# Graph attention layer: the residual of the attention turned back once and seeded by ScalarE, instead of two identity products a tile

**Profile.** The page is one execution under the profiler, slowest core; times in us unless marked ns, Lnnn a source line. Parts: engine busy times, 40 slices in busy tenths (PEclk is TensorE's granted clock), DMA queues, the critical chain, the costliest instruction groups (busy, mean ns, idle before and its releaser), DMA issues.

```text
span 363.5 us, 5249 instructions
## 1 busy us (share of the span) xinstructions
PE 322.0 (89%) x1622; PEld 271.7 (75%) x1622; DVE 287.3 (79%) x678; ACT 169.9 (47%) x407; POOL 222.3 (61%) x287
## 2 busy tenths in 40 slices
PE   2999997548568499999999999999999999999983
PEld 1698886427456388888888888888888888888873
DVE  5977879299989997899989989998998858724010
ACT  3999954611423355344726543571633425434210
POOL 6674017777777777777777777777776777201000
PEclk9999999967999879999999999999999999999999
DMA  8996959697788567668776887774565657101001
GB/s 236 280 244 253 236 195 349 199 269 233 197 245 206 159 153 221 149 179 200 201 193 157 229 206 198 182 215 125 157 184 156 168 137 227 44 2 58 2 29 33
DMA packets 29878, 64.58 MB, mean 178 GB/s; under 512 B 4491, under 2 KB 15015, under 8 KB 29848
## 3 DMA queue, kind: packets, MB, share of 16 engines
q0 software_dynamic: 16416, 48.22, 50.4%
q1 hardware_dynamic: 13408, 15.99, 13.2%
q10 hardware_dynamic: 24, 0.01, 0.0%
HBM read 72.63 MB, written 6.29 MB: 217 GB/s over the span
## 4 chain that ended last, share of the span: by engine, by line
PE 55%; DVE 26%; issue 7%; DMA 5%; POOL 3%; ACT 2%; DVEq 0%; POOLq 0%; ACTq 0%
PE wide L1513 12%; PE lines L1469 12%; PE turned L1527 11%; DVE logits L1112 7%; DVE near L1101 5%; PE lines L1344 4%; PE turned L1345 4%; PE turned L1490 3%; PE small L1391 2%; PE turned L1487 2%; DMA near<-kv_saved,far_index 2%; DMA near<-kv_saved,index 2%; DVE values L1130 2%; POOL near L540 2%; DVE top L944 1%
## 5 line engine op out<-in xcount | busy, mean ns | idle before, releaser
L540 POOL DMA_INDIRECT near<-kv_saved,index x160 | 161.8, 1012 | 51.6 <-issue 49.5
L1469 PE MATMUL lines<-values,ident 128*128 128x264 f32 x320 | 75.9, 393 | 7.3 <-DVE values L1130 6.0
L1469 PEld LDWEIGHTS lines<-values,ident 128*128 128x128 f32 x320 | 61.3, 194 | 18.5 <-issue 8.2
L1513 PE MATMUL wide<-yT,w 128*128 128x256 f32 x256 | 61.0, 389 | 0.0
L1527 PE MATMUL turned<-w,hidden 128*128 128x256 f32 x256 | 58.5, 382 | 1.4 <-DVE result L1153 1.4
L1101 DVE TENSOR_TENSOR near<-near,lines 128x2560 f32<-128x2560 f32 x16 | 45.0, 2814 | 13.8 <-DMA near<-kv_saved,index 13.8
L1527 PEld LDWEIGHTS turned<-w,hidden 128*128 128x128 f32 x256 | 47.5, 190 | 9.2 <-DVE result L1153 3.4
L1513 PEld LDWEIGHTS wide<-yT,w 128*128 128x128 f32 x256 | 48.8, 195 | 6.3
L1130 DVE TENSOR_TENSOR values<-near,small 128x2816 f32<-128x2816 f32 x16 | 49.4, 3085 | 3.1 <-ACT small L716 3.1
L1112 DVE TENSOR_REDUCE logits<-near 128x88 f32<-128x2816 f32 x16 | 49.3, 3080 | 0.0
L729 ACT ACTIVATE context<-lines,sums_inverse 128x32 f32<-128x32 f32 x128 | 24.5, 307 | 37.4 <-DVE sums_inverse L1137 37.4
(11 more groups left out here) (148 smaller groups left out, 510.1 us busy)
## 6 DMA issues: line engine op xcount, KB each, us to landing
adjacency<-in_adj POOLq DMA_DIRECT2D x16, 512.0 KB, 7.6
kv_saved<-kv_out SPq DMA_DIRECT2D x3, 1024.0 KB, 6.3
near<-kv_saved,index POOLq DMA_INDIRECT x160, 3.8
ht<-in_L_gnn_h_target SPq DMA_DIRECT2D x4, 512.0 KB, 18.1
w<-in_L_gnn_W SPq DMA_DIRECT2D x2, 1024.0 KB, 8.8
xr<-in_x SPq DMA_DIRECT2D x8, 256.0 KB, 4.9
out<-result SPq DMA_DIRECT2D x8, 256.0 KB, 3.5
xs<-in_x SPq DMA_DIRECT2D x3, 512.0 KB, 6.3
```

The source lines that it names most:

```text
L540: pool.indirect_dma_start(out=near[:, n % RING, s, :], out_offset=None, in_=kv_saved, in_offset=bass.IndirectOffsetOnAxis(ap=ids.bitcast(U ...
L1469: pe.matmul(acc, ident[:], values[:, s, :], start=(s == 0), stop=False)
L1513: mm = pe.matmul(wide[:, f % 2, half * 2 * P:(half + 1) * 2 * P], w1[:, d, fs], yT[:, e % 2, d, :], start=(d == 0), stop=(d == DC - 1))
```

**Timings so far.**

| what | value |
|---|---|
| time, median of 3 runs | 365.14 us (363.66 to 366.06) |
| the profiled execution | 365.13 us, span 363.5 us |
| busy: PE / DVE / POOL / ACT | 322.0 / 287.3 / 222.3 / 169.9 us |
| PE busy from 200 to 240 us | 39.78 of 40 us |
| DVE busy from 90 to 105 us | 14.79 of 15 us |
| ACT copy of 128x512 out of a PSUM bank, with GELU (L753) | 607 ns, mean of 32 |

**Task.**

```python
h  = maximum(layernorm(x), 0)                       # x: 2048 x 256
hs = layer_norm(h, ln1_scale, ln1_bias)
ht = layer_norm(h_target, ln1_scale, ln1_bias)
q  = (ht @ Wq + bq) / sqrt(32)                      # 8 heads of 32
k, v = hs @ Wk + bk, hs @ Wv + bv
logits = where(adj != 0, q . k, -1e30)              # sparse: a few neighbours a row
ctx = softmax(logits) @ v
ht  = ht + ctx @ Wo + bo                            # the residual of the attention
ht  = layer_norm(ht, ln2_scale, ln2_bias)
out = x + ht + gelu(ht @ W1) @ W2                   # W1: 256 x 1024
```

**Modification.**

`ht` (rows on the partitions) becomes the tensor that lives through the loop, and `ht2` the one whose space is used again later. All 16 tiles of `ht2` are turned back by products with the identity, a pair of tiles (512 columns of the bank `wide`) at a time, and ScalarE copies each bank into `ht`: four pairs before the loop, four in its first two rounds. In the loop ScalarE copies a tile of `ht` into the bank of `attend`, after the copy of the context; a small product of constants in that bank comes ahead of it. `attend` keeps only the two products with `Wo`.

```diff
+            def keep_rows(e):                                   # ScalarE
+                act.wait_ge(restored, e + 1)
+                nc.scalar.copy(ht[:, pair_of(e), :].rearrange("p t d -> p (t d)"), wide[:, e % 2, :]).then_inc(rows_kept, 1)
...
             square(5)
+            for e in range(KEPT_FIRST):                         # KEPT_FIRST = 4
+                keep_rows(e)
...
+            def seed_residual(n):
+                act.wait_ge(context_out, n + 1)
+                nc.scalar.copy(attended_ps, ht[:, n, :]).then_inc(seeded, 1)
...
                     copy_context(n - 1)
+                    seed_residual(n - 1)
...
                     weights_to_sum(n)
+                for k in kept_in(n):                            # pairs 4 and 5 in round 0, 6 and 7 in round 1
+                    keep_rows(k)
...
+            def restore_rows(e):                                # TensorE
+                pe.wait_ge(t_affine, DC * NCH)
+                if e >= 2:
+                    pe.wait_ge(rows_kept, e - 1)
+                for t in range(2):
+                    n = 2 * e + t
+                    for d in range(DC):
+                        mm = pe.matmul(wide[:, e % 2, t * D + d * P:t * D + (d + 1) * P], ht2[:, d, n * P:(n + 1) * P],
+                                       ident[:], start=True, stop=True)
+                mm.then_inc(restored, 1)
...
             put_in_words(2)
+            for e in range(KEPT_FIRST):
+                restore_rows(e)
...
             def turn_context(n):
...
-                    mm = pe.transpose(context_ps[:, d * P:(d + 1) * P], context[:, d * P:(d + 1) * P], ident[:])
-                mm.then_inc(context_turned, 1)
+                    pe.transpose(context_ps[:, d * P:(d + 1) * P], context[:, d * P:(d + 1) * P], ident[:])
+
+                pe.matmul(attended_ps, powers[:, 0, :], powers[:, 0:2, :], start=True, stop=False).then_inc(context_turned, 1)
 
             def attend(n):
                 pe.wait_ge(context_out, n + 1)
-                for d in range(DC):
-                    pe.matmul(attended_ps[:, d * P:(d + 1) * P], ht2[:, d, n * P:(n + 1) * P], ident[:],
-                              start=(d == 0), stop=False)
+                pe.wait_ge(seeded, n + 1)
                 for d in range(DC):
                     mm = pe.matmul(attended_ps, context_T[:, d, :], wo[:, d, :], start=False, stop=(d == DC - 1))
```

More of the change, by code:

```diff
@@ L125, in graph_attention @@
         w2 = sb("w2", [P, FC, D], F32)
-        ht2 = sb("ht2", [P, DC, S], F32)
+        ht = sb("ht", [P, ST, D], F32)
         q_rows = sb("q_rows", [P, ST, D], F32)
@@ L167, in graph_attention @@
             with ExitStack() as targets:
-                ht = sb("ht", [P, ST, D], F32, targets)
+                ht2 = sb("ht2", [P, DC, S], F32, targets)
         with ExitStack() as early:
@@ L182, in graph_attention @@
             slow_qT = sb("slow_qT", [P, GROUPS, P], F32, slow)
-            slow_ht = sb("slow_ht", [P, DC, P], F32, slow)
+            slow_ht = sb("slow_ht", [P, D], F32, slow)
             slow_adj = sb("slow_adj", [P, 2, S // 2], BF16, slow)
@@ L257, in graph_attention @@
         divided = sem("divided")
+        restored = sem("restored")
+        rows_kept = sem("rows_kept")
         context_turned = sem("context_turned")
+        seeded = sem("seeded")
         context_out = sem("context_out")
@@ L379, in finished_in, with kept_in @@
             return pair_in(n, 6)
+        KEPT_FIRST = 4
+        def kept_in(n):
+            return range(KEPT_FIRST + 2 * n, min(KEPT_FIRST + 2 * n + 2, NP))
         FIRST_SQUARES = 5
@@ L436, in _ @@
                                  ).then_inc(slow_q_in, 16)
-                    sp.dma_start(slow_ht[:], ht2[:, :, bass.ds(j * P, P)]).then_inc(slow_q_in, 16)
+                    sp.dma_start(slow_ht[:], ht[:, bass.ds(j, 1), :].rearrange("p o d -> p (o d)")).then_inc(slow_q_in, 16)
                     sp.dma_start(slow_x[:], x_rows[:, bass.ds(j, 1), :].rearrange("p o d -> p (o d)")
@@ L805, in _ @@
                     copy_context(m - 1)
+                    seed_residual(m - 1)
                 if m < ST:
                     weights_to_sum(m)
+                for k in kept_in(m):
+                    keep_rows(k)
                 if e is not None:
@@ L1270, in _ @@
                     dve.wait_ge(slow_attended, j + 1)
-                    nc.vector.tensor_copy(y_, small[:, 0, 0:D]).then_inc(slow_mixed, 1)
+                    dve.wait_ge(slow_q_in, j * 32 + 32)
+                    nc.vector.tensor_tensor(y_, small[:, 0, 0:D], slow_ht[:], ALU.add).then_inc(slow_mixed, 1)
                     dve.wait_ge(slow_mixed, base + 1)
@@ L1547, in _ @@
                     sum_up(n)
+                for k in kept_in(n):
+                    restore_rows(k)
                 c = normed_in(n)
@@ L1626, in _ @@
                     for d in range(DC):
-                        pe.matmul(small[:, 0, d * P:(d + 1) * P], slow_ht[:, d, :], ident[:], start=(d == 0), stop=False)
-                    for d in range(DC):
                         mm = pe.matmul(small[:, 0, 0:D], slow_context[:, d, :], wo[:, d, :],
-                                       start=False, stop=(d == DC - 1))
+                                       start=(d == 0), stop=(d == DC - 1))
                     mm.then_inc(slow_attended, 1)
```

**After the run.** The kernel now needs 1.1% more time.

The kernel after takes 369.26 us (367.66 to 370.14) beside 365.1 us of the kernel before, a ratio of 1.0114 with a 95% interval of 1.0094 to 1.0134: slower by about 4.1 us. Its profiled execution took 369.33 us, with a span of 367.6 us (365.13 and 363.5 us before).

The account below looks back on a forecast made before the run. TensorE was taken to bound the loop from about 130 us on, with VectorE busy almost without a gap from 71 to 126 us. The terms 365.14 + 0.5 + 0.5 gave about 366.1 us; predicted 366.0 us, range 362.3 to 368.3.

Parts of the forecast that it names:

- Pairs 4 to 7 fall into idle time of both engines: In the loop's first two rounds: turning back and copying the last four pairs costs nothing on TensorE or ScalarE.
- a wait of VectorE of 0.7 us: At the first tile's exponentials: VectorE waits about 0.7 us for ScalarE, part of which a later gather wait may absorb.
- The copies ahead of the loop: Before the first exponentials: first bank ready near 77.2 us, four copies of about 0.6 us end near 79.8.
- the sum had 0.5 us for it: Forecast total, 365.14 + 0.5 + 0.5 = about 366.1 us; one 0.5 us stands for the copies ahead of the loop.
- TensorE bounds the loop: In the loop from about 130 us on: TensorE is the limit; from 71 to 126 us VectorE is busy almost without gap.
- the start after a wait: In each tile's chain on TensorE: 0.27 of the identity products' 0.71 us, which the products with Wo now pay.
- the strongest way to the other side: In the loop: weights load during the seed, saving 0.27 us a tile, some 4 us, giving 361.5 us; over 1% faster: 0.10.

**Why the prediction was wrong.**

**The main cause.** The kernel became 1.1% slower because the copies that turn the residual into rows were put into ScalarE's order ahead of work that the loop was waiting for. With the same copies and the same products, and only the first four copies moved behind the first tile's exponentials and the last two behind the copy of y and the square of the second round, the kernel took 365.2 us, a ratio of 1.0010 (0.9987 to 1.0033) to the kernel before, in place of 1.0114. With only the copies of the second round moved, the ratio was 1.0031: that place is worth about 3.0 us of the 4.1 us.

**"Pairs 4 to 7 fall into idle time of both engines": the step that failed.** The prediction gave the copies of the last four pairs no cost, as both engines had idle time where they were put. Before the division of the second tile ScalarE had been idle for 7.9 us, and TensorE for 3.2 us behind the sum of that tile. But ScalarE runs in order, and its copies of pairs 6 and 7 wait for TensorE, which turns these pairs back behind the sum of the second tile. While ScalarE waits 9.93 us for that, the copy of y and the square of the adjacency (2.01 us with its reading) stand behind, and then the division of the second tile behind all of them. The product that the copy of y reads was done at 99.4 us, and the copy ran at 109.67 us. The square ran at 109.93 us, and at 96.98 us before. The division could have begun near 108.3 us, and began at 111.84. So the exponentials of the third tile came late, VectorE waited 2.30 us for them, and the third tile's weighing product (VectorE's product of the gathered rows with the exponentials) began at 114.99 us, and at 111.22 us before. The Trainium skill ("TensorE: Matmul & The Clock Gate", in "Architectural detail: the array is 16× 32×32, not 1× 128×128") says that ScalarE's and VectorE's queues are strictly first in, first out. The trace agrees: nothing on ScalarE overtook the copy that waited 9.93 us.

**Why a delay of a few us at the start was kept to the end.** The prediction saw a wait of VectorE of 0.7 us and let a later wait for a gather absorb part of it. Part of a delay can be made up before the third tile: with the turning back and its copies alone added to the kernel before, VectorE was 3.0 us late at the second weighing product and 2.0 us at the third. Behind that it is not: the kernel after was 3.8 us late at the third product and 3.5 to 4.5 us at the following ones. VectorE's own work stands behind that product, and so do its moments of the first pair, which GpSimd needs before its next gathers. GpSimd waited 4.49 us for them, and 0.96 us before; with both groups of copies moved it waited under 0.1 us. From 164 us on every pair takes 32.4 us in both kernels, so the 4.1 us are never made up. Whether GpSimd or VectorE carries the delay is not separated by a run.

**The copies ahead of the loop were mis-sized.** The prediction had VectorE wait 0.7 us; it waited 1.49 us, and the first weighing product began 1.7 us late. The prediction had the first bank ready about 0.9 us after TensorE began and then set the four copies one behind the other at 0.6 us each, as if the next banks were ready. But a pair is four products with the identity, in f32 with two records each, and the 32 records of the four pairs took 3.98 us, about 1 us a pair. So the copies, at 0.58 us each, waited for TensorE and came 0.9 to 1.0 us apart, and the last ended near 80.9 us in place of 79.8. This place is the smaller one, some 0.8 us by the ratios, which is within their spread; the sum had 0.5 us for it.

**The two halves of the change act on each other, which the prediction did not consider.** The turning back and its copies alone made a ratio of 1.0043, the changed loop alone 1.0018, together 1.0114. In the three kernels that still added the residual of the first tile by identity products, the sum of the second tile took 4.69 us; in the five that didn't, 6.22 to 7.71 us, by one execution of each. The granted clock from 100 to 104 us was 0.57 in the kernel after, with 0.50 (1.2 GHz) from 101 to 103 us and 1.00 (2.4 GHz) from 104 us on, and 1.00 throughout before. A slow sum alone costs nothing clear of the noise: with both groups of copies moved it took 6.22 us, at a ratio of 1.0010. With copies that wait for work behind that sum it lies on the path: giving the first tile alone its identity products back brought the ratio from 1.0114 to 1.0066, about 1.8 us, near the 6.26 - 4.69 = 1.57 us by which the sum was shorter; it began 3.2 us behind the weighing product of its tile in both, so the seed of that tile was not on the path. That the absence of the products is why the clock fell is argued from these eight kernels: the sum of the first tile, ahead of which the kernel after and this last one are alike, took 7.45 us in one and 6.26 us in the other, so the clock also differs between executions. The same page of the Trainium skill ("What's actually happening") says that TensorE is throttled by default and that activity releases it. The trace of the kernel after agrees in so far as the clock was back at 1.00 from 104 us on, behind the first products of the sum.

**"TensorE bounds the loop" was a wrong reading with a right conclusion.** In the loop the prediction set the start after a wait and the seed against the saved identity products and found no gain. That sum held: the seed and its hand-overs in place of the identity products leave 1.64 us where 1.63 us was, with the start after the wait paid again (1.10 us in place of 0.87 us), so the strongest way to the other side, weights loaded while the seed runs, did not come. But the limit was not TensorE, though it was busy 39.78 of 40 us: that no gain came was in part luck, as a shorter chain on TensorE would have brought none to the pace either. With no residual at all, neither identity products nor seed, a pair still took 32.39 us (32.44 before), and the whole kernel won 0.4%. What fits is GpSimd: it issues 22 gathers a pair, one about every 1.3 us, and in that run it waited for another engine at most 0.7 us at a time between 196 and 262 us. No run changed GpSimd's work alone, and VectorE was busy 38.2 of 40 us there, so this reading of the limit stays argued; that less work on TensorE does not quicken the loop is shown.

**The number.** 366.0 us with a range up to 368.3 us was given, and 369.26 us measured. The term that was missing from the sum is the copies of pairs 6 and 7, set at nothing and worth about 3.0 us by the ratios. The claim of idle time looked at how long the engines were idle and not at what stood behind the new copies.

**What to carry to other kernels.**

Idle time of an engine is free only for work whose inputs are ready when its turn comes: ask what a new instruction waits for, and what stands behind it in the same queue. Put side work behind the steps that other engines wait for, and see whether a delay reaches the engine that paces the loop, since there it is kept to the end. An engine that is busy 99% of a stretch need not be its limit; leaving its disputed work out altogether is a cheap way to find out.

**What the runs showed of the hardware.**

- The clock of a sum went with what stood in front of it and not with the length of the gaps, by one execution of each kernel. In the kernel before, 0.71 us of identity products and 1.03 us of products with `Wo` came behind a gap of 2.43 us and ahead of one of 1.29 us, and the 20 products of the sum took 4.69 us at a granted clock of 1.00. In the kernel after, products with `Wo` alone (1.10 us) came between gaps of 1.07 and 1.26 us, and the sum took 6.26 us, from 101 to 103 us at 0.50. The other six kernels fall in line, 4.69 us with identity products in front and 6.22 us or more without.
- TensorE was busy 39.8 of 40 us in the loop before, and taking its identity products out without a replacement left the time of a pair nearly where it was (32.44 and 32.39 us), with TensorE still busy 39.3 of 40 us.
